# A two-layer graph network on one core: two banks' shift of the last expert tile's rows, three short products on constants, one closing product less per adjacency block

## The diff under test

The units of `last` begin in bank 4 in place of bank 2, and `xnT1` begins in bank 0 as before. So the last two units of `last` leave banks 2 and 3 for banks 4 and 5, and the third turned chunk, in bank 2, now follows unit 6 and not unit 8. Two products on constants of 256 columns are put ahead of the first three turns, behind a wait for unit 4's bank, and a third behind these turns. Each adjacency window ends with one closing product in place of two.

```diff
-         6, staggered("ao", "tT"), "gate0", "rank", "last", 0, "xnT1", 6, "wo0", ...
+         6, staggered("ao", "tT"), "gate0", "rank", 4, "last", 0, "xnT1", 6, "wo0", ...
...
-                for q in range(2):
-                    mm = pe.matmul(psum[:, o + 512 * q:o + 512 * q + WMIN], zero_bf[:, :], iota_src[:, 0:WMIN],
-                                   start=False, stop=True, skip_group_check=True)
-                mm.then_inc(win_full, 1)
+                pe.matmul(psum[:, o + 512:o + 512 + WMIN], zero_bf[:, :], iota_src[:, 0:WMIN],
+                          start=False, stop=True, skip_group_check=True).then_inc(win_full, 1)
...
+            take_bank("xnT1", 0)
+            for _ in range(2):
+                pe.matmul(bank(6, P, D // 2), onesf[0:NP, :], rows[:, 0, 0:D // 2], start=True, stop=True)
             for c in range(3):
                 turned_when_normal("xnT1", N2, 3, c)
+            pe.matmul(bank(6, P, D // 2), onesf[0:NP, :], rows[:, 0, 0:D // 2], start=True, stop=True)
             stage_out(pe, "xnT1", 3)
```

More of the change, by code:

```diff
@@ L90 @@
 ORDER = ["xnT0", "hp", "mq", "mk", "mv", "cntR", "mkv", "mks", "mM", "mz", "agg", staggered("mp", "yT"),
-         6, staggered("ao", "tT"), "gate0", "rank", "last", 0, "xnT1", 6, "wo0", "nk", "ffa0", "ffb0", "nq", "nks", "nz",
+         6, staggered("ao", "tT"), "gate0", "rank", 4, "last", 0, "xnT1", 6, "wo0", "nk", "ffa0", "ffb0", "nq", "nks", "nz",
          6, "wo1", "nv", "nkv", "ffa1", "ffb1", "nM", [("np", 0)], "gN", [("np", c) for c in range(1, NC)], [("zT", 0), ("zT", 1)], "b2", [("zT", 2), ("zT", 3), ("zT", 4)], "gate1", "h1a", "pb", "h1b", "o1"]
```

## The computation

```python
edge_index = jnp.stack([src, dst])
xn = _layernorm(x, axis=-1)                                   # x is 625 x 512
x = x + _L0_gnn_ref(xn, W, edge_weight, src, dst) + _L0_mix_ref(xn[None], ...)[0]
x = x + _L0_ffn_ref(_layernorm(x, axis=-1)[None], ...)[0]     # attention, then 8 experts, top 1
xn = _layernorm(x, axis=-1)
x = x + _L1_gnn_ref(xn, edge_index, ...) + _L1_mix_ref(xn[None], ...)[0]
x = x + _L1_ffn_ref(_layernorm(x, axis=-1)[None], ...)[0]
...
def _L0_gnn_ref(h, weight, edge_weight, src, dst):            # 20000 edges, dst sorted
    msgs = (h @ weight)[src] * edge_weight[:, None]
    return jax.nn.relu(jax.ops.segment_sum(msgs, dst, num_segments=h.shape[0]))
...
def _L0_ffn_ref(...):
    ...
    idx, gw = jnp.argmax(probs, axis=-1), jnp.max(probs, axis=-1)
    out = jnp.einsum('ne,end->nd', jax.nn.one_hot(idx, E), out_all) * gw[:, None]
```

## The kernel as it stood

| what | value |
| --- | --- |
| median of 3 runs | 1139.64 us (1137.36 to 1143.34) |
| the profiled execution's own time | 1142.96 us, its span 1141.0 us |
| TensorE busy | 1091.7 us, 96% of the span |
| VectorE busy | 560.9 us, 49% |
| chain that ended last, TensorE's part | 83% (line 692, the adjacency's products: 6%) |
| adjacency windows | about 45 to 121 us |
| last tile's rows, their merge, the turns | about 640 to 658 us |
| 645 to 650 us | TensorE busy 2.98 of 5.00 us, granted clock 1.00 |
| 655 to 662 us | TensorE busy 6.53 of 7.00 us, granted clock 0.86 |
| 662 to 670 us | TensorE busy 8.00 of 8.00 us, granted clock 1.00 |

### Its profile

How to read it: one execution, slowest core, us unless ns; L and a number is a source line. 1 busy time by engine, 2 the same in 40 slices (tenths; PEclk the granted TensorE clock), 3 DMA queues, 4 the chain that set the end, 5 groups by cost and what they waited for, 6 DMA issues and landing times.

```text
span 1141.0 us, 20087 instructions
## 1 busy us (share of the span) xinstructions
PE 1091.7 (96%) x7353; PEld 732.0 (64%) x7354; DVE 560.9 (49%) x1409; ACT 371.3 (33%) x931; POOL 128.2 (11%) x183
## 2 busy tenths in 40 slices
PE   3899999999999989999999899999999999999999
PEld 2588646468777554455544477787577878755764
DVE  7999738645455421111221445454333555587741
ACT  1012212045555412122211344554124555412630
POOL 1046460020000020010110530000000000001000
PEclk9999999999999999999999899999999999999999
DMA  4100475001000469700899730000210000010001
GB/s 133 38 1 3 130 200 212 1 28 29 20 10 1 179 248 400 310 16 16 339 403 403 287 153 28 29 29 1 74 56 28 29 29 1 1 37 1 1 2 45
DMA packets 21404, 112.71 MB, mean 99 GB/s; under 512 B 5128, under 2 KB 6905, under 8 KB 15199
## 3 DMA queue, kind: packets, MB, share of 16 engines
q1 hardware_dynamic: 15864, 100.95, 23.6%
q0 software_dynamic: 5472, 10.83, 3.6%
HBM read 102.78 MB, written 8.98 MB: 98 GB/s over the span
## 4 chain that ended last, share of the span: by engine, by line
PE 83%; DMA 6%; DVE 5%; issue 2%; ACT 2%; POOL 1%; DVEq 1%; SPq 0%; POOLq 0%
PE psum L624 11%; PE psum L807 9%; PE psum L1004 7%; PE psum L830 6%; PE psum L692 6%; PE psum L861 6%; DMA arena<-in_moeW 5%; PE psum L981 5%; PE psum L812 5%; PE psum L843 5%; PE psum L1127 3%; PE psum L1031 3%; PE psum L642 3%; PE psum L1105 3%; PE psum L764 2%
## 5 line engine op out<-in xcount | busy, mean ns | idle before, releaser
L624 PE MATMUL psum<-arena 128*125 128x512 f32 x320 | 140.0, 593 | 0.8 <-ACT arena L1201 0.7
L1231 ACT ACTIVATE arena<-arena,small 125x625 f32<-125x625 f32 x120 | 97.0, 809 | 89.9 <-DVE small L1620 89.9
L807 PE MATMUL psum<-arena 128*128 128x313 f32 (+1 forms) x384 | 112.2, 441 | 2.9 <-ACT arena L1169 1.6
L1306 ACT ACTIVATE arena<-psum,cols 128x64 f32<-128x64 f32 x224 | 47.4, 358 | 185.1 <-PE psum L990 185.1
L1004 PE MATMUL psum<-arena 128*64 128x256 f32 x896 | 103.6, 390 | 3.7 <-DMA arena<-in_moeW 3.7
L624 PEld LDWEIGHTS psum<-arena 128*125 128x125 f32 x320 | 59.2, 188 | 73.6 <-issue 70.1
L981 PE MATMUL psum<-arena 128*64 128x512 f32 x448 | 99.2, 594 | 3.7 <-DMA arena<-in_moeW 1.9
L807 PEld LDWEIGHTS psum<-arena 128*128 128x128 f32 x384 | 71.0, 192 | 32.2 <-issue 3.7
L1620 DVE CUSTOM_DVE_ANT_0 arena<-psum,cnt_adj 125x625 f32<-125x625 f32 x80 | 61.5, 806 | 58.8 <-PE psum L830 58.8
L1004 PEld LDWEIGHTS psum<-arena 128*64 128x64 f32 x896 | 64.9, 140 | 38.4 <-issue 7.4
L1239 ACT ACTIVATE arena<-psum 125x500 f32<-125x500 f32 x120 | 63.7, 583 | 73.3 <-PE psum L843 73.3
(11 more groups left out here) (295 smaller groups left out, 1425.3 us busy)
## 6 DMA issues: line engine op xcount, KB each, us to landing
arena<-in_moeW SPq DMA_DIRECT2D x32, 2048.0 KB, 18.2
arena<-in_att SPq DMA_DIRECT2D x36, 256.0 KB, 2.8
arena<-in_l1W SPq DMA_DIRECT2D x2, 2048.0 KB, 11.9
token_rows<-arena POOLq DMA_DIRECT2D x19, 128.0 KB, 5.2
rows<-in_rows SPq DMA_DIRECT2D x1, 2240.0 KB
expert_rows<-arena POOLq DMA_DIRECT2D x17, 128.0 KB, 5.0
arena<-in_gnnWo SPq DMA_DIRECT2D x2, 1024.0 KB, 5.6
arena<-token_rows POOLq DMA_DIRECT2D x14, 128.0 KB, 6.9
```

The costliest lines, as they stand in the source:

```text
L624: mm = pe.matmul(bank(b, NP, D), srcT[:, k, c * NP:(c + 1) * NP], w[:, k, :], start=(k == 0), stop=(k == KC - 1))
L807: mm = pe.matmul(bank(b, P, width), aw[:, w, k, :], srcT[:, k, o:o + width], start=(k == 0), stop=(k == KC - 1))
L1231: act.activation(Sx[u % 3][h], Sx[u % 3][h], ACT.Exp, bias=small[0:NP, 80 + n:81 + n], scale=-1.0, accum_out=small[0:NP, 120 + n:121 + n]) ...
```

## Forecast, written ahead of the run

VectorE and TensorE were taken to set the adjacency windows' pace; merge, turns and first projections the exit, with the clock the larger term. Sum: 1139.6 - 3.4 - 0.4 = 1135.8, given as 1136.0 us, range 1131.5 to 1140.5.

## Measured

About level: a run takes 0.26% less time than it did.

The kernel after takes 1139.87 us (median of 20 runs, 1136.7 to 1142.96), the kernel before 1142.26 us (median of 20 runs, 1137.36 to 1149.87). The ratio is 0.9974 with a 95% interval of 0.9961 to 0.9986: 3.0 us faster (0.0026 of 1142.26), at least 1.6 and at most 4.5 us. The two profiled spans differ by more, 1134.8 against 1141.0 us; the profile after is that of the fastest of the 20 runs (1136.7 us).

The account below looks back on a forecast made before the run.

Parts of the forecast that it names:

- The third turn: Experts' exit: with unit 6 ahead of it, this turn, its copy and the first projection start about 0.8 us earlier.
- The products: Experts' exit: products on constants lie in TensorE's pauses, 1.1 and about 0.8 us, cost nothing, should hold full clock.
- the clock's term: Experts' exit: at full clock projection and last turns run faster; everything behind comes about 3.4 us earlier, 0.8 included.
- The closing products: Adjacency windows: twenty of 40 leave, 2.2 us at most, of which 0.4 us was counted.
- The way to the other side: Behind the exit: clock falls anyway or later, 3 us lost waiting for second head pair's weights; 1141 us with 1 us delay.
- The sum and the chances: Whole kernel: 1136.0 us; faster by over 0.5%: 0.14, within 0.5%: 0.82, slower: 0.04.

## Review

### Why the prediction was right or wrong

The main cause: the short products on constants keep TensorE at its full clock, 2.4 GHz, through the merge at the experts' exit, and the shift of the banks lets the third turn go about 1 us earlier. From the first merge to the exponential table load the exit took 12.8 us with both; 13.78 with the products and no shift, 14.33 with the shift and no products, 15.46 with neither, where the clock fell to its lower level and the first projection took 4.06 us for 2.37. That is 2.65 us for both together, and the timed gain is 3.0 us (1.6 to 4.5).

- The third turn, said to come 0.8 us earlier with its bank behind unit 6: right. Taking the shift back with the products kept cost 0.97 us.
- The products, said to lie in TensorE's pauses, to cost nothing and to hold the clock: right. All five executions that had any of them held it, all three that had none lost it. In these three TensorE did nothing but turns and pauses between the product of the last unit and the first projection; in the other five a product on constants stood in between. Whether the turns by themselves count for the clock no run here tells.
- The size of the clock's term, said to be 2.6 us of the 3.4 at the exit: this step failed. It was read off one execution, in which the clock stayed low for about 6.8 us and the last turns were slow too; against that execution the exit gained 3.9 us in all. In the two other executions without these products it stayed low for about 3.4 us, and holding it was worth 1.68 us without the shift and 1.52 with it, one execution each. Over the 20 runs of the kernel before that were timed beside the experiments the mean granted clock was 0.994 to 0.999. At 0.999 all low stretches of a run together are 1.1 to 3.4 us long (0.0005 to 0.0015 of 1140 us, at half speed), so the long fall is not in every execution; none of the 20 reached 1.000, three of 20 after the change did. The mean over the 20 rose only from 0.9967 to 0.9974 with the change, by estimate 1.6 us less at the lower level in an execution (0.0007 of 1140 us, at half speed) and so less than one short fall; in both kernels the clock also falls elsewhere. How often the fall at the exit is there, and how often it is long, was not measured, so the clock's part of the timed 3.0 us stays open.
- The closing products, said to be worth 0.4 us and 2.2 at most: too high. The bound was wrong, as 20 of 40 products took only 0.5 us of busy time with them (4.4 to 3.9), the second of a pair being mostly hidden behind the first. And the loops did not become shorter: from the first one-hot write to the last 76.0 us before, 75.9 after, and 76.7 with this part alone, where the clock was low for the first part of the loops. From the 61st of the 222 writes on, with the clock full in all three, they took 56.97, 56.94 and 56.95 us. VectorE is busy for nearly all of that time.
- The way to the other side, a wait for the second head pair's weights: it did not come. The work from the exponential table load to the next table load took 131.2 us in every kernel, so what the exit gained was kept to the end.
- The sum and the chances: 3.8 us were forecast and 3.0 measured, within 0.5% as thought likeliest, but clear of zero. The interval of the timed gain, 1.6 to 4.5 us, does not exclude 3.8; what speaks against the size of the clock's term are the traces. The absolute time of 1136.0 us was 3.9 us too low: 2.6 of it is its base, a median of three runs of 1139.64 us where 20 runs gave 1142.26, and the rest is the smaller gain, 2.4 us between the two medians where 3.6 was forecast.

The profiled spans, 6.2 us apart, would mislead here: 1.8 us of that difference lie in the experts, which the change does not touch. Their stretch between two table loads took 237.0 and 237.6 us in the two executions whose clock stayed full in it, and 237.7 to 243.1 us in the six whose clock fell there, for 3.4 to 24.5 us in all.

### What to carry to other kernels

Where TensorE waits in short pieces for another engine's small steps, read the granted clock of the stretch behind the wait as well as the wait itself: 0.6 us of products on constants in the pause was enough to keep the clock in one execution here, which was worth 1.5 us. When a unit waits though its data are ready, look at who owned its PSUM bank; a shift in the dealing order cost nothing here. And size a term of the clock from several executions: here the fall at the same place took about 6.8 us in one and 3.4 us in two others.

### What the runs showed of the hardware that was not expected

The assertions of loaded loop limits, 20 (40 instructions) on each of TensorE and VectorE, were thought to cost 0.5 us; with them the whole change took 1.0042 times the kernel before, without them 0.9974, which is 7.8 us. The timeline of VectorE shows it in the pause ahead of the first one-hot write. After the change:

```profile
43.08 10.11 DVE L1516 TENSOR_SCALAR arena<-arena 125x628 bf16<-125x628 f16 x33 [0.57 <-PE psum L682]
```

With the shift alone and the assertions:

```profile
49.86 3.40 DVE L1512 TENSOR_SCALAR arena<-arena 125x628 bf16<-125x628 f16 x10 [6.71 <-PE psum L682]
```

The pause was 6.0 to 8.6 us in the six runs in place of 0.57. Behind it the clock was at its lower level for some 7 to 10 us of the loops in every one of them (0.70 from 40 to 50 us and 0.78 from 50 to 60 with the shift alone, 1.00 in both after the change), and the loops took up to 1.6 us longer, 77.6 us against 75.9. The pause differs by 2.6 us between the six runs, as much as the effects in question, so their times alone would not have told the parts apart; the exits in the traces did.
